# Value projections inside the passes, 16-bit rounding and matmul biases in the preparation, feed-forward weights transposed between heads

### What is the reference?

```python
x = x + tanh(g_xattn[0]) * attn0(LN(x), ctx)   # 16 heads of 16, q k v through fq, softmax through unsigned fq
x = x + tanh(g_ffn[0])   * ffn0(LN(x))         # weights rounded to -s, 0, s with s = mean |w|; silu(h1) * h3
x = x + tanh(g_xattn[1]) * attn1(LN(x), ctx)   # 16 heads of 128, 4 kv heads, RMS norm of q and k
x = x + tanh(g_ffn[1])   * ffn1(LN(x))         # block formats (32 values share a scale) for weights and inputs

# inside attn0
q = (x @ Wq + bq) / sqrt(16);  k, v = split(ctx @ Wkv + bkv)
q, k = fq(q, per row and head), fq(k, per row and head);  v = fq(v, over all rows of a column)
attn = fq_unsigned(softmax(q @ k.T), per row);  out = (attn @ v) @ Wp + bp
```

### What does the change do?

Four kinds of edit, in program order. The QT memset on GpSimd moves ahead of the power for the first normalisation. Biases of keys and queries are added by one more matmul with `first`, a tile whose first row is ones and whose other rows are zero; the rounding of keys, queries and values is done by writing 16-bit integers instead of adding and subtracting a large constant, and the query's three copies become one broadcast operation. The two first query tiles and the absolute sums go into the key loop; the first half of the value columns goes between query tiles 6 and 7, the second half behind the first scores, and the ternary scales behind the first four minima. The last feed-forward's weights are transposed at heads 44, 47, 50 and 53 and, for two of six groups, behind the first gate and up matmuls; both halves of the output projection share one PSUM bank, so that bank 7 is free for this.

```diff
 # GpSimd
+            po.memset(first, 0.0).then_inc(consts, 1)
...
+            po.memset(first[0:1, :], 1.0).then_inc(consts, 1)
...
+            po.memset(QT.rearrange("p a b -> p (a b)").bitcast(f32), 0.0).then_inc(qt_zero, 1)
             po.wait_ge(q0_var, 1)
             po.tensor_tensor(st[:, 16:24], st[:, 8:16], st[:, 128:136], op=ALU.pow).then_inc(q0_rstd, 1)
-            po.memset(QT.rearrange("p a b -> p (a b)").bitcast(f32), 0.0).then_inc(qt_zero, 1)
 # TensorE, preparation
+            pe.wait_ge(ld_rows, 32)
...
+                    last = nc.tensor.matmul(bank(g % 2)[:, a * D:(a + 1) * D], first, bk0, start=False, stop=True)
...
+                nc.tensor.matmul(bank(4 + t % 2)[:, 0:D], first, bq0, start=False, stop=True).then_inc(q0_mm, 1)
...
             for g in range(NK // 2):
                 if g + 2 < NK // 2:
                     k0_project(g + 2)
+                if g == 5:
+                    q0_columns(0)
+                    q0_columns(1)
                 if g:
                     k0_columns(g - 1)
-
-            pe.wait_ge(ld_wq0, 16)
-            q0_columns(0)
-            q0_project(0)
-            q0_columns(1)
-            q0_project(1)
+                if g == 6:
+                    pe.wait_ge(ld_wq0, 16)
+                    q0_project(0)
+                if g == 7:
+                    q0_project(1)
             k0_columns(NK // 2 - 1)
...
+                if t == 6:
+                    v0_columns(0)
             pe.wait_ge(tern_abs, 3)
-            for j in range(NC):
-                pe.wait_ge(v0_q, j + 1)
...
-            pe.wait_ge(a_done, 1)
-            pe.wait_ge(t_free, full[0])
+            pe.wait_ge(q0_xTs, NT)
+            pe.wait_ge(t_free, NK + NT + 2)
...
-            for u in range(3):
+            scores(0, 0)
+            scores(0, 1)
+            v0_columns(1)
+            for u in (1, 2):
                 scores(u, 0)
                 scores(u, 1)
             for u in range(NU):
+                if u == 2:
+                    pe.wait_ge(t_free, full[0])
+                if u == 20:
+                    pe.wait_ge(tern_s, 1)
+                    pe.wait_ge(a_done, 1)
 # TensorE, heads and last feed-forward
+            def weight_columns(i, bk):
+                pe.wait_ge(mx_done, NM // 3 * (i // 2 + 1))
+                if 1 <= i < 4:
+                    pe.wait_ge(f_wTs, i)
+                for k in range(8):
+                    f = (i // 2) * 2048 + (k * D + (i % 2) * P if i < 4 else (i % 2) * INT + k * P)
+                    last = nc.tensor.transpose(bank(bk, bf16)[:, k * P:(k + 1) * P], mx_q[:, f // MC, f % MC:f % MC + P], idb)
+                last.then_inc(f_wT, 1)
...
                 p_columns(2 * n + 3)
+                if n in weights_at:            # {44: 0, 47: 1, 50: 2, 53: 3}
+                    weight_columns(weights_at[n], 7)
                 project1(n)
...
-            pe.wait_ge(mx_done, NM)
-            for i in range(6):
...
-            pe.wait_ge(f_wTs, 6)
...
             gate_up(0)
+            weight_columns(4, 5)
+            weight_columns(5, 7)
             gate_up(1)
 # ScalarE
...
-                if g == NK // 2 - 1:
+                if g == 5:
                     q0_copy(0)
+                    q0_copy(1)
...
+                if g == 5:
+                    act.wait_ge(ld_tern, 96)
+                if g >= 5:
+                    i, w = g - 5, (w1T, w3T, w2T)[g - 5]
+                    nc.scalar.activation(view(late + 2 * TK, [HB * D]), w.rearrange("p a b -> p (a b)"), ACT.Abs,
+                                         accum_out=st[:, i:i + 1]).then_inc(tern_abs, 1)
+                    act.wait_ge(tern_abs, i + 1)
...
+                if t == 6:
+                    v0_copies(0)
+            v0_copies(1)
...
+                if n in weights_at:
+                    weight_copy(weights_at[n], 7)
+            nc.scalar.activation(st[:, 508:509], st[:, 507:508], ACT.Silu)
...
             qa_copy(0)
             gate(0)
+            weight_copy(4, 5)
+            weight_copy(5, 7)
             qa_copy(1)
 # VectorE, key group (queries alike, reading the PSUM bank qp)
-                V.tensor_tensor(kf.rearrange("p (a n) -> p a n", a=2), bank(g % 2).rearrange("p (a n) -> p a n", a=2),
-                                bk0.unsqueeze(1).to_broadcast([P, 2, D]), op=ALU.add).then_inc(k0_b, 1)
...
-                link(V.tensor_reduce(amax, kf3, AX.X, ALU.max, apply_absolute_value=True))
+                link(V.tensor_reduce(amax, kp, AX.X, ALU.max, apply_absolute_value=True))
                 link(V.tensor_scalar(s, amax, 1.0 / 127.0, 1e-8, op0=ALU.mult, op1=ALU.max))
                 link(V.reciprocal(r, s))
-                link(V.tensor_tensor(kf3, kf3, r.unsqueeze(2).to_broadcast([P, 32, HD0]), op=ALU.mult))
-                link(V.tensor_scalar(kf, kf, ROUND, -ROUND, op0=ALU.add, op1=ALU.add))
+                V.tensor_tensor(ki3, kp, r.unsqueeze(2).to_broadcast([P, 32, HD0]), op=ALU.mult).then_inc(k0_b, 1)
...
-                for i in range(3):
-                    last = V.tensor_scalar(QS[:, t % 2, :, 16 * i:16 * i + 16], f3, ROUND, -ROUND, op0=ALU.add, op1=ALU.add)
+                V.tensor_tensor(QS[:, t % 2, :, 0:48].rearrange("p h (i d) -> p h i d", i=3),
+                                qp.unsqueeze(2).to_broadcast([P, H0, 3, HD0]),
+                                r.unsqueeze(2).unsqueeze(3).to_broadcast([P, H0, 3, HD0]), op=ALU.mult).then_inc(q0_b, 1)
                 if t:
                     v0_maximum(t - 1)
+                if t == 5:
+                    v0_round(0)
             v0_maximum(NT - 1)
+            v0_round(1)
```

More of the change, by code:

```diff
@@ L109, in build_flamingo @@
         sA = view(take(NU + 2), [NU + 2])
-        sB = view(take(NU + 2), [NU + 2])
+        first = view(take(P), [P])
         st = view(take(512), [512])
@@ L125, in build_flamingo @@
         xnT0 = view(raw_at + 3 * HB * D + NT * D, [2, NC, P])
-        QS = view(late + 8192, [2, H0, 64], bf16)
-        qf = view(late + 8192 + 1024, [2, D])
+        QS = view(late + 8192, [2, H0, 64], i16)
         vT = view(late, [NC, TK])
@@ L145, in build_flamingo @@
         kn1 = view(r2 + 8192, [2, 512])
+        weights_at = {44: 0, 47: 1, 50: 2, 53: 3}
         xqT = view(on_at, [NB, NC, 2 * P])
@@ L184, in build_flamingo @@
             sem(n) for n in ("k0_mm", "k0_b", "k0_deq", "k0_hi", "k0_r1", "k0_mid", "k0_lo"))
-        q0_var, q0_rstd, q0_xn, q0_xT, q0_xTs, q0_mm, q0_b, q0_qs = (
-            sem(n) for n in ("q0_var", "q0_rstd", "q0_xn", "q0_xT", "q0_xTs", "q0_mm", "q0_b", "q0_qs"))
+        q0_var, q0_rstd, q0_xn, q0_xT, q0_xTs, q0_mm, q0_b = (
+            sem(n) for n in ("q0_var", "q0_rstd", "q0_xn", "q0_xT", "q0_xTs", "q0_mm", "q0_b"))
         v0_mm, v0_ev, v0_q = sem("v0_mm"), sem("v0_ev"), sem("v0_q")
@@ L267, in _ @@
             po.memset(st[:, 128:192], -0.5).then_inc(consts, 1)
+            po.memset(first, 0.0).then_inc(consts, 1)
             po.memset(KS, 0.0).then_inc(consts, 1)
-            po.memset(QS, 0.0).then_inc(consts, 1)
+            po.memset(QS.rearrange("p a h d -> p (a h d)").bitcast(f32), 0.0).then_inc(consts, 1)
             po.memset(st[:, 506:507], LN255).then_inc(consts, 1)
-            po.wait_ge(consts, 8)
+            po.wait_ge(consts, 9)
+            po.memset(first[0:1, :], 1.0).then_inc(consts, 1)
             po.affine_select(out=idf, in_=idf, compare_op=ALU.not_equal, fill=1.0, base=0, pattern=[[-1, P]],
@@ L399, in k0_project @@
                     for c in range(NC):
-                        last = nc.tensor.matmul(bank(g % 2)[:, a * D:(a + 1) * D], ctxT[:, c, (2 * g + a) * P:(2 * g + a + 1) * P],
-                                                Wkv0[:, c, 0:D], start=(c == 0), stop=(c == NC - 1))
+                        nc.tensor.matmul(bank(g % 2)[:, a * D:(a + 1) * D], ctxT[:, c, (2 * g + a) * P:(2 * g + a + 1) * P],
+                                         Wkv0[:, c, 0:D], start=(c == 0), stop=False)
+                    last = nc.tensor.matmul(bank(g % 2)[:, a * D:(a + 1) * D], first, bk0, start=False, stop=True)
                 last.then_inc(k0_mm, 1)
@@ L418, in q0_project @@
                 for c in range(NC):
-                    last = nc.tensor.matmul(bank(4 + t % 2)[:, 0:D], xnT0[:, t % 2, c, :], Wq0[:, c, :],
-                                            start=(c == 0), stop=(c == NC - 1))
-                last.then_inc(q0_mm, 1)
+                    nc.tensor.matmul(bank(4 + t % 2)[:, 0:D], xnT0[:, t % 2, c, :], Wq0[:, c, :],
+                                     start=(c == 0), stop=False)
+                nc.tensor.matmul(bank(4 + t % 2)[:, 0:D], first, bq0, start=False, stop=True).then_inc(q0_mm, 1)
             def k0_columns(g):
@@ L452, in v0_project, with v0_columns @@
                 last.then_inc(v0_mm, 1)
+            def v0_columns(j):
+                pe.wait_ge(v0_q, j + 1)
+                for m in range(2):
+                    tb = t_bank()
```

(94 more changed lines are left out.)

25 lines of the change are left out of this document (11 added, 14 removed).

### Where does the old version spend its time?

One profiled execution on the slowest core, in us unless ns is written; L12 is line 12 of the kernel. 1 busy time (PEld: TensorE's weight loads), 2 busy tenths in 40 slices (PEclk: granted clock), 3 DMA queues, 4 the chain that ended last, 5 costly groups with the idle time before them and its releaser, 6 DMA issues.

```text
span 1096.4 us, 16531 instructions
## 1 busy us (share of the span) xinstructions
PE 905.3 (83%) x5742; PEld 597.4 (54%) x5794; DVE 882.8 (81%) x1751; ACT 644.9 (59%) x1063; POOL 171.8 (16%) x289
## 2 busy tenths in 40 slices
PE   2767667677887887787896999999999999999755
PEld 1543223334454554454554777777777777777433
DVE  5968799999999998996653588788878887788496
ACT  0568666777877876785442555555555555555533
POOL 5440011101110110011331011111111111111022
PEclk8869565778997998899998999999999999999888
DMA  4400499999999999999203000000000000000000
GB/s 154 168 1 0 89 170 170 157 192 166 182 182 157 181 182 156 171 181 208 75 1 115 1 1 1 1 1 1 1 1 1 1 1 1 1 1 1 1 10 29
DMA packets 277682, 85.37 MB, mean 78 GB/s; under 512 B 266848, under 2 KB 274272, under 8 KB 277344
## 3 DMA queue, kind: packets, MB, share of 16 engines
q1 hardware_dynamic: 273712, 78.40, 38.4%
q10 hardware_dynamic: 3888, 5.91, 1.6%
HBM read 16.14 MB, written 1.05 MB: 16 GB/s over the span
## 4 chain that ended last, share of the span: by engine, by line
PE 50%; DVE 31%; issue 9%; ACT 6%; POOL 2%; DMA 1%; ACTq 0%; DVEq 0%; POOLq 0%
DVE arena L1153 24%; PE PS L703 11%; PE PS L682 10%; PE PS L692 5%; PE PS L659 5%; PE PS L714 5%; ACT arena L817 3%; PE PS L624 2%; PE PS L670 2%; PE PS L487 1%; PE PS L531 1%; PE PS L419 1%; PE PS L559 1%; DMA arena<-in_x 1%; POOL arena L373 1%
## 5 line engine op out<-in xcount | busy, mean ns | idle before, releaser
L1153 DVE TENSOR_SCALAR_CACHE_REDUCE arena<-PS,arena 128x1024 f32<-128x1024 f32 x256 | 330.0, 1311 | 28.8 <-PE PS L487 12.9
L884 ACT ACTIVATE arena<-arena 128x2048 int16<-128x2048 f32 x128 | 256.3, 2002 | 103.5 <-POOL arena L314 102.9
L487 PE MATMUL PS<-arena 128*128 128x512 bf16 x464 | 176.5, 460 | 87.1 <-DVE arena L1153 81.0
L964 ACT ACTIVATE arena<-arena 128x512 f32<-128x512 f32 x128 | 92.5, 722 | 171.6 <-DVE arena L1307 171.6
L682 PE MATMUL PS<-arena 128*128 128x512 f32 x256 | 133.6, 604 | 0.0
L703 PE MATMUL PS<-arena 128*128 128x256 f32 x512 | 127.1, 391 | 1.3 <-ACT arena L974 1.3
L487 PEld LDWEIGHTS PS<-arena 128*128 128x128 bf16 x512 | 34.1, 103 | 160.4 <-DVE arena L1153 151.3
L703 PEld LDWEIGHTS PS<-arena 128*128 128x128 f32 x512 | 92.3, 189 | 31.4 <-ACT arena L974 21.1
L351 POOL TENSOR_TENSOR arena<-arena 128x2 f32<-128x2 f32 x64 | 44.6, 696 | 379.3 <-DVE arena L1291 379.3
L500 PEld LDWEIGHTS PS<-arena 128*128 128x128 f16 x2048 | 74.0, 99 | 45.6 <-issue 20.8
L1304 DVE SCALAR_TENSOR_TENSOR arena<-PS,arena 128x512 f32<-128x512 f32 x128 | 95.8, 749 | 2.8 <-PE PS L682 1.9
(11 more groups left out here) (174 smaller groups left out, 1334.0 us busy)
## 6 DMA issues: line engine op xcount, KB each, us to landing
arena<-in_ctxT SPq DMA_DIRECT2D x4, 512.0 KB, 10.6
arena<-arena SPq DMA_TRANSPOSE x128, 4.5
arena<-in_Wq SPq DMA_DIRECT2D x1, 2048.0 KB, 7.7
arena<-in_Wo SPq DMA_DIRECT2D x1, 2048.0 KB, 13.2
arena<-in_x ACTq DMA_DIRECT2D x1, 1024.0 KB, 9.6
arena<-in_Wg SPq DMA_DIRECT2D x1, 1024.0 KB, 5.3
arena<-in_Wu SPq DMA_DIRECT2D x1, 1024.0 KB, 7.9
arena<-in_Wd SPq DMA_DIRECT2D x1, 1024.0 KB, 11.1
```

The source lines that it names most:

```text
L487: last = nc.tensor.matmul(bank(2 * half + n), QT[:, u, :], kT[:, (u % H0) // 2, half * 1024 + n * 512:half * 1024 + (n + 1) * 512], start= ...
L884: nc.scalar.activation(e16[:, u % 4, :], nS[:, u % 2, :], ACT.Exp, bias=nb1[:, u % 2:u % 2 + 1], scale=-1.0, accum_out=sA[:, u:u + 1]).the ...
L964: nc.scalar.activation(sE[:, j % 2, :], sS[:, j % 2, :], ACT.Exp, bias=st[:, 260 + j % 4:261 + j % 4], accum_out=st[:, 264 + j % 4:265 + j ...
L1153: V.tensor_scalar(nS[:, u % 2, half * 1024:(half + 1) * 1024], PS[:, 2 * half:2 * half + 2, :].rearrange("p a b -> p (a b)"), nsq[:, u:u + ...
```

### How fast was the old version?

| what | value |
|---|---|
| median of 3 runs | 1100.61 us |
| profiled execution, own time and span | 1098.27 us, 1096.4 us |
| busy over the span: PE, DVE, ACT, POOL | 83%, 81%, 59%, 16% |
| chain that ended last, by engine | PE 50%, DVE 31%, issue 9%, ACT 6%, POOL 2% |
| 0 to 117.4 us: granted clock | 0.80 to 40 us, 0.70 to 75 us, 0.92 after |
| 610 to 1005 us: PE busy, ACT busy | 394.4 and 225.0 of 395 us |
| ACT copy of 8 transposed blocks (L817), mean | 1018 ns |
| PE query projection matmul (L419, 128x256 f32), mean | 471 ns |
| ACT absolute sum (L872, 128x1536), mean of 3 | 1485 ns |

### What was expected?

The prediction took VectorE to pace the passes and TensorE the heads. Preparation −16 and seam net −3.5 took 1100.6 us to 1081 us, with 1073 to 1090 as the range.

### Did it help?

The edit saved 1.4% of the run time.

The kernel after takes 1085.34 us (1084.40 to 1085.72, four runs) against 1100.86 us, a ratio of 0.9858 with a 95% interval of 0.9841 to 0.9875: 15.5 us less. The traces' spans are 1083.3 and 1096.4 us, 13.1 us apart; the profiled execution of the kernel before was one of its shorter ones (1098.27 us).

A forecast was written before the change was run, and what follows sets the result against it.

The forecast's parts named there:

- The start: Preparation before the attention passes: key loop starts about 7 us earlier, one VectorE operation less per group gives 1 us; −8.
- The query projections moved into the key loop: Between key and query loops: about 7 us of projection work on the chain moves into TensorE's idle time; −6.
- the absolute sums there: Key loop: the absolute sums moved into it lengthen it by about 3 us.
- The bias matmuls of the queries: Query loop: eight bias matmuls, near 0.4 us each where they fall on the chain, lengthen it by about 1.5 us.
- The tail from the last query tiles to the first minimum: Absolute sums to first scores, 10.9 us: sums, ternary scales and half the value columns leave; −8.5.
- The +2 forecast for the first passes: First attention passes: they take up the other half of the value columns and the scales; +2 us.
- The seam: Between second attention and last feed-forward: six copies of 5.61 us can start with the last residual; −6.5.
- +3 in the heads: Heads: four groups of eight transposes at about 0.46 us each, and four ScalarE copies that may delay; +3 us.
- neither is shortened: Passes, paced by VectorE, and heads, paced by TensorE: the change shortens neither of them.

### Why the prediction came out right in direction and 4 us too low in the sum

The kernel became 15.5 us faster, 1100.9 to 1085.3 us, where I had said 1081 us. The main cause is the shorter preparation: the first minimum of the attention passes comes 13.7 us earlier. By the traces the seam before the last feed-forward gives 6.4 us more, and 4.8 us are lost in a stage that the change does not touch. (The traced executions lie 13.1 us apart, the times 15.5; the steps are told by the traces.) The steps one by one:

- The start, with the memset moved and one VectorE operation fewer in each key group, forecast −8: −8.0 at the first key transposes. A memset of 7.1 us on GpSimd had held up eight VectorE normalisations (9.45 us, now 2.68). With this one line moved alone, the kernel before took 1090.4 us on a chip where it took 1097.2; with it put back, the kernel after took 1092.4 us and its first minimum came 7.1 us later. It is the largest single piece. The move alone gave 6.7 us at the first key transposes. The other 1.3, which I had put down to the VectorE operation, was not tested by itself and is not always there: with the memset put back in the kernel after, these transposes came at 37.6 us, later than the 36.9 of the kernel before.
- The query projections moved into the key loop, forecast −6, and the absolute sums there, +3: the sum of the two was right (−3.0 us at the last key group's transposes) and both terms were too large. Of the 7.6 us that stood between the last two key groups, 4.65 remain as a step of the loop, and I had counted most of them as removable; no run moved the query projections back alone. The sums cost 0.2 to 0.7 us: the last two steps of the loop took 9.50 us with them, 8.85 with nearly all of their columns left out and 9.27 with the sums moved out of the loop. Behind the query tiles they had stood on the chain with 4.8 us.
- The bias matmuls of the queries, forecast +1.5: they cost 0.43 us in each tile, since projection, bias, transposes and copies follow one another without overlap, +2.6 over the six tiles up to the tail. Without this matmul the tile took 4.12 us instead of 4.55. Ahead of the first query tile's transposes the value projection also took 0.7 us longer than before (2.40 against 1.72).
- The tail from the last query tiles to the first minimum, forecast −8.5: it gave −6.3 (16.8 to 10.5 us). With the value columns, sums and scales put back there it took 16.7 us. The term missed that the value columns put among the query tiles would wait 1.95 us for a copy, and that the last value projection behind them would run at a granted clock of 0.56: 3.3 us on the chain. In the kernel without the query bias the same wait stood ahead of it and it took 1.8 us at 1.00, so these 1.5 us come and go with the clock. The +2 forecast for the first passes was +1.2 us at the fifth minimum.
- The seam, forecast −6.5 with +3 in the heads: −6.4 from the last residual to the first inner product, and +2.0 between the heads' first and last residual (315.4 to 317.4 us). The heads as a whole became only 0.3 us longer, since the stretch up to their first residual was 1.7 us shorter in this trace. With the weight transposes put back behind the last head, the former was 11.7 us again and the latter 316.0.
- The sum took the passes and the heads as unchanged ("neither is shortened") and put the stage between them at nothing, without a reason. This is the step that failed. From the last minimum to the first query of the heads it took 87.0 us instead of 82.2, with the same instructions: eight key matmuls that took 3.68 us took 5.38 us, at a granted clock of 0.69 in 10 us where the kernel before had 1.00. All seven traced kernels with 16-bit rounding, key bias matmuls and early query tiles in the preparation have this (85.9 to 88.3 us), and the three without do not (82.2, 82.2, 82.3). It isn't the layout: eight bytes of shift put into the kernel before left it at 82.3 us, and taken out of the kernel after at 85.9. It isn't when the stage starts: 6.6 us later it took 87.2. It isn't the seam, the sums, the query bias or the tail, each undone by itself, nor the memset, in its old place or its new one. What is left is the 16-bit rounding, the key bias, the earlier query tiles, or several edits together; they weren't separated, and the cause stays open. The traces show an earlier difference: behind the last minimum TensorE waits twice for the transposing DMA, for 0.65 to 0.75 us and then 1.8 to 1.9 us in the three, and for 1.25 to 2.5 us and then 1.1 to 1.8 us in the seven. In the kernel after the second wait ended 8.7 us behind the last minimum instead of 8.1, so that 0.6 of the 4.8 us were lost ahead of the low stretches. That these waits bring the lower clock is not shown. The low stretches lie behind waits for DMA and VectorE, but the kernel before has waits as long at the same place (1.90 us against 1.80) and keeps 1.00. The Trainium skill, page "TensorE: Matmul & The Clock Gate", section "What's actually happening", says that the low rate is the default and that activity releases it; the traces agree in that the low stretches follow waits, and show that such a wait alone doesn't decide it.

The passes themselves took between 382.8 and 388.3 us in ten traces, one of each kernel, with a mean granted clock between 0.90 and 0.97 in their second half. This spread is as large as a term of the sum. With the value columns, sums and scales put back behind the query tiles, 6.8 us of later start showed as only 3 us of time, because the passes were 5.5 us shorter in that trace. Whether this comes with their place was not settled; executions of one kernel also differ, those with the weight transposes put back by 6.1 us (1084.9 to 1091.0).

### What carries over to other kernels?

Read what stands beside a slow instruction before counting its work: eight normalisations of 0.33 us took 9.45 us because a memset of another engine ran, and moving one line was worth 7 us. When work is moved out from between two steps of a loop, subtract the loop's own period from what it seemed to cost; and work put mostly into an engine's waits inside that loop can be nearly free (4.8 us of sums for 0.2 to 0.7), while 0.43 us put on a chain without overlap is paid every time. When a piece is taken out to price it, compare the steps that it stood in and not only the whole: here the loop took 34.0 us either way. Compare traces stage by stage to the end: a third of what the preparation gained (4.8 of 13.7 us) was given back 400 us later, for the most part at a lower granted clock.

### What did the hardware show that I had not expected?

- Writing 16-bit integers costs VectorE nothing more: 2048 columns from f32 into int16 took 1.28 us, as the f32 pass of 1.29 us before did, and the second pass of 1.23 us fell away; and ScalarE copied 1024 columns in 1.02 us from bf16 and from int16 PSUM data.
- VectorE's statistics over 256 columns took 0.43 us with and without the GpSimd memset beside them; the normalisations of the same tiles waited for the memset's end.
- A stage with the same instructions, far behind the edits, ran in 82.2 to 82.3 us at the full granted clock in three kernels and in 85.9 to 88.3 us, with stretches at the low one, in seven others. It went with the form of the preparation and with nothing else that was varied.
